# Two cross-attention blocks restaged: stages for projection, attention and merge become one stage that walks tiles of 128 tokens

## The diff under test

`stage_cross` and `stage_merge` are removed. A new `stage_attend` takes their place: at0 does ca0 and ln0, at1 does pr1, ca1 and pr2. It runs 32 steps, each for one tile of 128 tokens, as a software pipeline: in step s the engines work on tile s for the entering projection, on tile s - TS for the scores, and so on to tile s - T3 for the outgoing norm. The query projection takes 256 tokens at once, the product with V and everything else 128. What passed between the fused stages through DRAM stays in SBUF; layer norm's scaling moves to ScalarE, and in at1 the gain and the shift of ln2 are folded into the query weights and bias. at0 has four x buffers, at1 two; at1 places `leave_turned`, `normalize_left`, `turned_out` and `att_out` otherwise on ScalarE than at0.

```diff
-def stage_merge(nc, tag, c, att_t, residual, norm, y_out, w=None, bias_row=None, norm_rows=None):
-def stage_cross(nc, tag, c, x_t, wq, q_bias, ctx_t, wk, k_bias, wv, v_bias, att_out, causal):
+def stage_attend(nc, tag, c, x_t, residual, ctx_t, wq, q_bias, wk, k_bias, wv, v_row, norm, y_out, causal,
+                 norm_rows=None, enter=None, leave=None):
+    NT = NCH * TT
+    PAIR = 2 * P
+    gain, shift, norm_t = norm
+    TQ = 2 if enter else 0
+    TS = TQ + 2
+    TI = TS + 1
+    TT2 = TS + 2
+    TW = TT2 if enter else TT2 + 1
+    TA = TT2 + 1
+    T3 = TA + 1
+    ER = 3
+    XR = 2 if enter else 4
...
+        e = st.sb("e", [P, ER, H, SK])
+        probs_t = st.sb("probs_t", [P, 2, H, P])
...
+        sc = st.psum("sc", [P, 2, BANK])
+        tp = st.psum("tp", [P, 2, BANK])
+        row_p = st.psum("row_p", [P, BANK])
+        turn_p = st.psum("turn_p", [P, BANK])
+        q_p = st.psum("q_p", [P, 2, PAIR])
+        att_p = st.psum("att_p", [P, G, P])
...
+            @block.gpsimd
...
+                for s in range(NT + T3):
+                    if enter:
+                        if live(s + 1):
+                            split_x(s + 1)
+                            bias_residual(s + 1)
+                        if live(s - 1):
+                            bias_entered(s - 1)
+                        if live(s):
+                            scale_entered(s)
+                    elif live(s + 2):
+                        split_x(s + 2)
+                    if live(s - TI):
+                        normalize(s - TI)
+                    if not enter and live(s - T3):
+                        norm_out(s - T3)
+                    if live(s - TA):
+                        scale_left(s - TA)
...
+            @block.scalar
...
+                def exp(m):
+                    act.wait_ge(lowered, 2 * m + 2)
+                    act.activation(e[:, m % ER], e[:, m % ER], ACT.Exp, scale=SCALE).then_inc(exp_done, 1)
+
+                def leave_turned(m, half):
+                    if half == 0:
+                        wait(act, weighed, m - 1)
+                    act.wait_ge(turned, 2 * m + half + 1)
+                    act.copy(probs_t[0:SK, m % 2, half * 2 * HG:(half + 1) * 2 * HG, :],
+                             tp[0:SK, :, :].rearrange("k b (h q) -> k (b h) q", h=HG)).then_inc(left, 1)
...
+                for s in range(NT + T3 + 1):
+                    if not enter and live(s - T3 - 1):
+                        turned_out(s - T3 - 1)
+                    if not enter and live(s - T3):
+                        normalize_left(s - T3)
+                    if enter:
+                        if live(s - 1):
+                            split_entered(s - 1)
+                        if live(s + 1):
+                            split_x(s + 1)
...
+                    elif live(s + 2):
+                        split_x(s + 2)
+                    if not enter and live(s - TW):
+                        att_out(s - TW)
+                    if live(s - TT2):
+                        leave_turned(s - TT2, 0)
+                    if enter and live(s - T3):
+                        normalize_left(s - T3)
+                    if live(s - TS):
+                        exp(s - TS)
+                    if enter and live(s):
+                        normalize_entered(s)
+                    if live(s - TQ):
+                        q_out((s - TQ) // 2, s % 2)
+                    if live(s - TT2):
+                        leave_turned(s - TT2, 1)
+                    if enter and live(s - T3):
+                        turned_out(s - T3)
+                    if enter and live(s - TW):
+                        att_out(s - TW)
...
+            @block.vector
...
+                def lower(m, half):
+                    hs = slice(half * 2 * HG, (half + 1) * 2 * HG)
+                    found = sc[:, :, 0:KEYS].rearrange("p b (h k) -> p b h k", h=HG)
+                    dve.wait_ge(scored, 2 * m + half + 1)
+                    dve.tensor_reduce(biggest[:, m % 2, hs].rearrange("p (b h) -> p b h", b=2), found, AX_X,
+                                      ALU.max).then_inc(max_done, 1)
...
+                for s in range(NT + T3):
+                    if not enter and live(s - T3):
+                        shift_left(s - T3)
+                    if enter:
+                        if live(s - TA):
+                            split_att(s - TA)
+                        if live(s - 1):
+                            split_entered(s - 1)
...
+                    if live(s - TS):
+                        lower(s - TS, 0)
+                    if enter and live(s - T3):
+                        shift_left(s - T3)
+                    if enter and live(s):
+                        enter_rows(s)
+                    if live(s - TI):
+                        invert(s - TI)
+                    if live(s - TS):
+                        lower(s - TS, 1)
...
+                    if not enter and live(s - TA):
+                        leave_rows(s - TA)
+                    if live(s - TQ):
+                        q_out((s - TQ) // 2, s % 2)
+                    if enter and live(s - TA):
+                        leave_rows(s - TA)
...
+            @block.tensor
...
+                def project(p, g):
...
+                    for kt in range(KT):
+                        last = mm3(pe, q_p[:, g % 2, :], wq_hi[:, kt, g * P:g * P + P], wq_lo[:, kt, g * P:g * P + P],
+                                   zq_hi[:, p % 2, kt, :], zq_lo[:, p % 2, kt, :], start=(kt == 0), stop=(kt == KT - 1))
+                    if g % 2:
+                        last.then_inc(q_done, 1)
+
+                def score(m, half):
+                    b, p, cols = m // (NT // B), m // 2, half_of_pair(m)
+                    pe.wait_ge(q_lo_done, p * G + 2 * half + 2)
+                    wait(pe, lowered, 2 * m + half)
+                    masked = causal and m % (NT // B) == 0
...
+                for s in range(NT + T3):
+                    if enter and live(s - 1):
+                        turn_entered(s - 1)
...
+                    if live(s - TS):
+                        score(s - TS, 0)
+                    if enter and live(s):
+                        enter_rows(s)
...
+                    if not enter and live(s - TW):
+                        weigh(s - TW)
+                    if not enter and live(s - TQ):
+                        project((s - TQ) // 2, s % 2 * 2)
+                    if live(s - TS):
+                        score(s - TS, 1)
+                    if not enter and live(s - TA):
+                        leave_rows(s - TA)
...
+                    if live(s - TT2):
+                        turn(s - TT2, 0)
+                    if enter and live(s - TQ):
+                        project((s - TQ) // 2, s % 2 * 2)
+                    if live(s - TQ):
+                        project((s - TQ) // 2, s % 2 * 2 + 1)
+                    if enter and live(s - T3):
+                        turn_left(s - T3)
+                    if live(s - TT2):
+                        turn(s - TT2, 1)
...
+                    if enter and live(s - TA):
+                        leave_rows(s - TA)
+                    if enter and live(s - TW):
+                        weigh(s - TW)
+                    if not enter and live(s - T3):
+                        turn_left(s - T3)
```

More of the change, by code:

```diff
@@ L497, in stage_ff @@
         st.close()
-def stage_merge(nc, tag, c, att_t, residual, norm, y_out, w=None, bias_row=None, norm_rows=None):
[L507 to L661, removed]
-                if w is not None:
-                    pe.wait_ge(weights.lo_made, len(w))
-                def body(n, u, use):
-                    if w is not None:
-                        x.pe_ready(pe, n)
-                    else:
-                        wait(pe, att_loaded[u], (use + 1) * 16)
-                    for t in range(TT):
-                        cols = slice(t * P, t * P + P)
-                        wait(pe, y_done, (n - 1) * TT + t + 1)
-                        for kt in range(KT):
-                            if w is not None:
-                                last = mm3(pe, acc[:, t, :], *x.halves(u, kt, cols), *weights.halves(kt),
-                                           start=(kt == 0), stop=(kt == KT - 1))
-                            else:
-                                last = pe.transpose(acc[:, t, kt * P:kt * P + P], att[:, u, kt, cols],
-                                                    c["ident"][:, :])
-                        last.then_inc(summed, 1)
-                        if t == 2 and not_first(n):
-                            ln.pe_turn(pe, n - 1)
-                over_chunks(pe, body)
-                ln.pe_turn(pe, NCH - 1)
-        st.close()
@@ L1685 @@
     COLUMNS[_name] = (sum(n for _, n in COLUMNS.values()), _n)
-ROWS = ("L0_ln_g", "L0_ln_b", "L0_b2", "L1_v_b", "L1_attn_proj_b", "L1_ca_proj_b", "L1_proj_b")
```

(31 more changed lines are left out.)

913 lines of the change are left out of this document (576 added, 337 removed).

## The computation

```python
# layer 0
Q = q @ Wq.T + bq;  K = k @ Wk.T + bk;  V = k @ Wv.T + bv      # q: x, k: context, 77 tokens
scores = einsum('bhqd,bhkd->bhqk', Q_, K_) / D_HEAD ** 0.5      # causal mask on [2048, 77]
att = einsum('bhqk,bhkd->bhqd', softmax(scores), V_)
att_h = layer_norm(att + q, ln_g, ln_b)
x = gelu(att_h @ W1.T + b1) @ W2.T + b2 + att_h
# layer 1
h = ln(x, ln1_g, ln1_b); a = causal self-attention of h
x = x + lin(a, attn_proj_w, attn_proj_b)
h = ln(x, ln2_g, ln2_b)
a = attend(heads(lin(h, q_w, q_b)), heads(lin(ctx, k_w, k_b)), heads(lin(ctx, v_w, v_b)), causal=False)
x = x + lin(a, ca_proj_w, ca_proj_b)
h = ln(x, ln3_g, ln3_b)
x = x + lin(gelu(lin(h, fc_w, fc_b)), proj_w, proj_b)
```

## Where the time went without the edit

| what | us |
| --- | --- |
| time, median of 3 runs | 3974.0 (3972.23 to 3974.22) |
| the profiled execution's own time | 3971.98 |
| its span | 3970.3 |
| TensorE busy (91%) | 3599.4 |
| VectorE busy (50%) | 1993.5 |
| ScalarE busy (34%) | 1360.2 |
| GpSimd busy (31%) | 1224.2 |
| ca0 and ln0 together (5 to 432) | 427 |
| pr1, ca1 and pr2 together (2625 to 3247) | 622 |

### Profiler output for the unedited kernel

How to read it: one execution, slowest core, us unless ns; L and a number is a source line. 1 busy time by engine, 2 the same in 40 slices (tenths; PEclk the granted TensorE clock), 3 DMA queues, 4 the chain that set the end, 5 groups by cost and what they waited for, 6 DMA issues and landing times. The chain is left out here.

```text
span 3970.3 us, 52485 instructions
## 1 busy us (share of the span) xinstructions
PE 3599.4 (91%) x18912; PEld 2580.9 (65%) x18912; DVE 1993.5 (50%) x4063; ACT 1360.2 (34%) x2464; POOL 1224.2 (31%) x745
## 2 busy tenths in 40 slices
PE   7984699999988988999999999967799669999999
PEld 5763488888876864455445544446576558888887
DVE  6885333333323227666666666526588443223332
ACT  4551211111113213555555555532455222111111
POOL 3434520000002101554454545465343544000000
PEclk9996799999998997999999999988899879999999
DMA  2118431111105554133223322136221653000000
GB/s 81 67 51 291 137 97 43 43 43 43 54 29 201 196 172 103 43 88 84 63 57 86 84 50 64 26 133 216 91 67 47 229 173 125 32 32 32 32 32 22
DMA packets 211998, 352.93 MB, mean 89 GB/s; under 512 B 27728, under 2 KB 45648, under 8 KB 211792
## 3 DMA queue, kind: packets, MB, share of 16 engines
q1 hardware_dynamic: 183376, 297.75, 24.2%
q10 hardware_dynamic: 28416, 52.44, 3.6%
HBM read 206.73 MB, written 142.86 MB: 88 GB/s over the span
## 5 line engine op out<-in xcount | busy, mean ns | idle before, releaser
L1567 ACT ACTIVATE sa_pt<-sa_sc 128x512 f32<-128x512 f32 (+3 forms) x1280 | 607.6, 537 | 500.2 <-PE sa_sc L1628 494.1
L440 DVE CAST ff_h_hi<-ff_act_out 128x512 fp32r<-128x512 f32 x256 | 144.0, 563 | 937.5 <-ACT ff_act_out L423 937.5
L423 ACT ACTIVATE ff_act_out<-ff_up,vector_columns 128x512 f32<-128x512 f32 x256 | 176.5, 689 | 1125.6 <-PE ff_up L79 1125.5
L1529 DVE TENSOR_REDUCE sa_part_max<-sa_mp 128x1 f32<-128x512 f32 x768 | 482.5, 683 | 155.9 <-PE sa_mp L1616 155.3
L1616 PE MATMUL sa_mp<-sa_ks,sa_qs 96*128 96x512 f32 (+3 forms) x1280 | 476.0, 391 | 38.3 <-DMA sa_qs<-qk 22.6
L1628 PE MATMUL sa_sc<-sa_qs,sa_ks 97*128 97x512 f32 (+3 forms) x1280 | 490.5, 402 | 6.2 <-ACT sa_pt L1567 5.9
L77 PE MATMUL ff_up<-ff_x_hi,ff_w_hi 128*128 128x512 f32 x1024 | 402.8, 393 | 41.5 <-POOL ff_w_lo L299 33.7
L1628 PEld LDWEIGHTS sa_sc<-sa_qs,sa_ks 97*128 97x128 f32 x1280 | 238.7, 190 | 294.3 <-ACT sa_pt L1567 152.5
L77 PE MATMUL ff_acc<-ff_w_hi,ff_h_hi 128*128 128x512 f32 x1024 | 402.3, 393 | 0.0
L79 PE MATMUL ff_up<-ff_x_hi,ff_w_lo 128*128 128x512 f32 x1024 | 402.3, 393 | 0.0
L78 PE MATMUL ff_up<-ff_x_lo,ff_w_hi 128*128 128x512 f32 x1024 | 401.8, 392 | 0.0
(11 more groups left out here) (165 smaller groups left out, 6147.2 us busy)
## 6 DMA issues: line engine op xcount, KB each, us to landing
sa_ks<-qk SPq DMA_DIRECT2D x93, 256.0 KB, 4.2
sa_qs<-qk SPq DMA_DIRECT2D x93, 256.0 KB, 4.6
att_t<-ca_att SPq DMA_DIRECT2D x64, 256.0 KB, 2.0
ff_x_raw<-norm_t SPq DMA_DIRECT2D x64, 256.0 KB, 5.9
ff_w_raw<-in_L_w SPq DMA_DIRECT2D x64, 256.0 KB, 2.7
qk<-qkv_hi SPq DMA_DIRECT2D x16, 1024.0 KB, 4.2
qk<-qkv_lo SPq DMA_DIRECT2D x16, 1024.0 KB, 6.5
pr_x_raw<-att_t SPq DMA_DIRECT2D x64, 256.0 KB, 3.2
```

The lines of the kernel that those rows point to most:

```text
L423: act.activation(act_out[:, j % 2, :], up[:, j % 2, :], ACT.Gelu, bias=b1[:, j:j + 1]).then_inc(gelu_done, 1)
L440: dve.tensor_copy(h_hi[:, j % 4, :], act_out[:, j % 2, :]).then_inc(hi_done, 1)
L1529: dve.tensor_reduce(found, mp[:, i % MP, 0:width], AX_X, ALU.max).then_inc(item_read, 1)
L1567: act.activation(pt[:, g % PT, h, start:CH], sc[:, (g * HG + h) % SC, start:CH], ACT.Exp, scale=SCALE).then_inc(exp_done, 1)
```

## A guess before measuring

TensorE was taken to bound the fused stages: at0 300 + 50 = 350 us and at1 480 + 55 = 535 us, 885 against 1049 us, so 3974 - 164 = 3810 us, with a range of 3740 to 3890 us.

## On the chip

Change in run time: -3.9%.

The changed kernel takes 3820.55 us (median of 4 runs, 3814.49 to 3821.99) against 3973.11 us (median of 4 runs) for the kernel before: the ratio is 0.9613, with a 95% interval of 0.960 to 0.9626. That is 152.6 us less, against 164 us forecast.

The account below looks back on a forecast made before the run.

Parts of the forecast that it names:

- The gain is the idle time of the merges: Two replaced stretches: TensorE idles 116 and 127 us; barriers, refills, weight loads and merge waits go, saving 164 us.
- The two stages' times: Fused stages: at0 takes 350 us and at1 535 us, 885 us against 1049 us before.
- The steps: TensorE per tile of 128 tokens: 9.5 us in at0, 15 us in at1, entered as 300 and 480 us.
- Setup, filling and draining: Both ends of the fused stages: about 50 us, added as 50 us in at0 and 55 us in at1.
- TensorE stays the bound with room beside it: Fused steps: TensorE needs 9.5 and 15 us per tile, VectorE comes next with 7.4 and 10.6 us.
- VectorE's estimate of work: Per tile, from elements and instructions: 7.4 us in at0 and 10.6 us in at1.
- Splitting the projection into 256 columns costs almost nothing: Query projection: cost goes by columns, so 256 in place of 512 adds only a few hundredths of a microsecond per matmul.
- The forecast's strongest case for a slower kernel: Fused stages: two score banks and fixed orders cause waits, steps 13 and 19 us, kernel 4059 us; chance of slower 0.06.

## Looking back

### Why the prediction was right in its size, and where it was wrong

**The gain is the idle time of the merges, and that was forecast.** The change takes the residual, norm and projection stages that stood between barriers and does their work inside the attention's steps. Over the two fused stretches TensorE's idle time fell from 243 to 114 us and its busy time from 806 to 785 us, 150 us together, where the kernel became 152.6 us faster (3973.1 to 3820.55). For the first stage it is shown by a run that took only its norm out of the fused stage again: attention 315 us plus merge 127 us in place of 362 us, and the kernel back at 3899.98 us. In that merge TensorE is busy for 48 of 128 us at a granted clock of 0.66. Before the change TensorE idled for 169 us in the three merges and for 74 us in the two attention stages. That the second fused stage gained its 85 us in the same way is argued from this; its merges were not taken apart again. The merge's operations did not go; they were given time that the other engines left unused.

**The two stages' times were close, in part by luck: 350 and 535 us forecast, 362 and 537 measured.** This hides two errors of opposite sign. The steps were put at 9.4 and 15 us (300 and 480 us over 32 tiles) and are 9.26 and 14.20 us, 32 x 23.46 = 751 us rather than 780. Setup, filling and draining were put at 50 and 55 us; what is left beside 32 steps is 362 - 296 = 66 us and 537 - 454 = 83 us, 44 us more. The start and the end of the second stage show it: in its first 65 us TensorE is busy for 49, in its last 52 us for 34. The pipeline, in which the last operation on a tile comes 9 steps after its first, runs partly empty at both ends, and that term of the sum was too small.

**The step that failed: "TensorE stays the bound with room beside it".** The forecast compared each engine's sum of work per tile, found VectorE at 7.4 and 10.6 us below TensorE at 9.5 and 15, and took the largest as the period. With one product in three of the query projection left out, 0.95 us of TensorE's work per tile and 61 us in all, the kernel took 3818.2 us and the steps stayed at 9.25 and 14.20 us. What sets them are loops of waits: in the first stage VectorE lowers the scores by their maximum, sums the exponentials and inverts the sum, GpSimd normalizes, scales the previous rows and computes 1/std, and VectorE waits for that before it lowers the next tile, 9.26 us around with no matmul in it. In the second stage TensorE's transposes, VectorE's sum and second lowering and ScalarE's exp and scaling follow each other, 14.20 us around. With GpSimd's two operations on the previous rows put behind the 1/std the kernel took 3803.55 us, with no work taken from any engine. With that and VectorE's second lowering put ahead of its sum in the second stage, the same products left out did pay: 3769.9 us and a second step of 13.17 us, with TensorE busy 99% of the time. The size came out all the same because TensorE was busy for 8.7 of the 9.26 us and for 13.9 of the 14.20 us, so the loops were only 0.6 and 0.3 us longer than its own work. Nothing in the forecast ensured that; had a loop been 3 us longer, the range would have been missed. VectorE's estimate of work was sound: in the step of 9.26 us it was busy for 76.5% of the time, 7.1 us, against 7.4.

**Splitting the projection into 256 columns costs almost nothing: right.** The changed kernel's matmuls of 256 columns start 0.12 us apart (242.25, 242.37, 242.49) where 512 columns take 0.23. A weight load of 190 ns stands in front of every matmul, and the loads start 0.12 us apart too, so they overlap one another. The Trainium skill, TensorE: Matmul & The Clock Gate, Back-to-back issue gap, gives N/2.4 + 2.5 ns for an isolated matmul at full clock, which is an estimate of 109 ns for 256 columns and 216 ns for 512; for a stream of loads and matmuls, which this is, it gives about 131 ns at 512 columns. The trace (119 to 120 ns and 227 to 230 ns, at a granted clock of 1.00) is within 14 ns of the first at both widths and far from the second, and the measurement decides.

**The forecast's strongest case for a slower kernel was real in kind, and not reached.** It was that few score banks and fixed orders make the engines wait for each other, with steps of 13 and 19 us. The waits exist, but close at 9.26 and 14.20 us. Another wait, that for the loads of x, shows how near such steps lie: with two x buffers in place of four in the first stage the steps there take 10.9 to 12.9 us and the kernel 3866.52 us, 46 of the first stage's 65 us lost. The forecast did not price these buffers. What they buy is that a load is issued two steps sooner: with two, it was issued in the step of its use, behind a store that waits for GpSimd, though its buffer had long been free. Two buffers with an earlier load were not run.

**Less traffic is not the cause.** With every store of the fused stages made three times, 67 MB more, the kernel took 3823.27 us, 2.7 us above the changed kernel. The reads that the change saves were not put back.

### What to carry to other kernels

Stages between barriers that leave the bounding engine idle, or at its low clock, are worth fusing into the stage beside them. The saving to expect is their idle time, less the emptier start and end of a deeper pipeline. For the period of a fused step compare not only the engines' sums but every loop that goes from an engine through others back to its own next tile: a short operation (1/std) queued behind a long one that nobody waits for can set the step, and reordering it costs nothing. Before paying for less arithmetic, take some out and see if the step moves. Issue loads early, and look at what the queue that issues them waits for first: here a load landed 3.6 us after its issue, and issuing it in the step of its use, behind a store, cost 46 us where two steps sooner hid it.

### What the runs showed of the hardware that was not expected

The product with V went from 512 to 128 columns per matmul at no cost: 16 heads of 128 tokens take 1.08 us in the fused stage, where the old one took 1.06 us for 4 heads of 512 tokens, the same amount of work. The old kernel's row and the new one's:

```profile
186.68 1.06 PE L1164 MATMUL ca_att_p<-ca_probs_t,ca_v_now 77*32 77x512 f32 x8
```

```profile
240.78 1.08 PE L1816 MATMUL at_att_p<-at_probs_t,at_v 77*32 77x128 f32 x32 [0.32 <-ACT at_probs_t L1478]
```

Single rows of the timeline show this; no run varied the width alone. The transposes of the norm ran at different granted clocks: 0.66 in the stretch of the merge alone, where they stand between waits and TensorE is busy for 48 of 128 us, and 1.00 at 200 to 300 us of the fused stage, where they stand between matmuls and TensorE is busy for 94 of 100 us.
